# Graph attention on one core: a one-word memset behind each indirect transfer, and one-hots stored tile by node

**Profile.** How to read it: one execution, slowest core, us unless ns; L and a number is a source line. 1 busy time by engine, 2 the same in 40 slices (tenths; PEclk the granted TensorE clock), 3 DMA queues, 4 the chain that set the end, 5 groups by cost and what they waited for, 6 DMA issues and landing times. The chain is left out here.

```text
span 3292.2 us, 55395 instructions
## 1 busy us (share of the span) xinstructions
PE 2338.4 (71%) x15474; PEld 1789.8 (54%) x15475; DVE 1689.9 (51%) x4581; ACT 1046.9 (32%) x2249; POOL 1895.4 (58%) x1841
## 2 busy tenths in 40 slices
PE   5879988888888988898466655655666666666514
PEld 4766666566565665665355545545555555555513
DVE  6763343334343434333356555555655556656575
ACT  0002222222222222222244344444444444444403
POOL 4225565655666666666566666566556655556355
PEclk9998777777778778777656566677666666667655
DMA  4211111111111111111133333333333332323423
GB/s 176 56 42 48 50 43 46 42 49 43 50 44 50 43 50 43 43 50 42 41 82 84 85 87 81 82 82 82 82 82 82 84 85 79 83 81 83 56 46 91
DMA packets 143792, 217.95 MB, mean 66 GB/s; under 512 B 40177, under 2 KB 100511, under 8 KB 143485
## 3 DMA queue, kind: packets, MB, share of 16 engines
q0 software_dynamic: 70528, 133.75, 16.1%
q1 hardware_dynamic: 60203, 74.08, 8.1%
q10 hardware_dynamic: 13018, 9.60, 1.1%
HBM read 188.81 MB, written 28.48 MB: 66 GB/s over the span
## 5 line engine op out<-in xcount | busy, mean ns | idle before, releaser
L972 POOL DMA_INDIRECT attend_kv<-kv_rows,attend_rec x880 | 912.8, 1037 | 592.6 <-DMA attend_kv<-kv_rows,attend_rec 316.2
L672 POOL DMA_INDIRECT sorted_records<-rank_record,rank_row x832 | 814.2, 979 | 551.8 <-issue 230.3
L808 DVE TENSOR_TENSOR rank_picked<-rank_slot_ps,rank_hot_hi 128x416 f32<-128x416 f32 x104 | 93.2, 896 | 712.2 <-PE rank_slot_ps L746 437.8
L1023 PE MATMUL attend_sum_ps<-attend_wv,attend_hot 128*128 128x136 f32 x1760 | 413.5, 409 | 7.8 <-DVE attend_wv L1171 7.8
L1023 PEld LDWEIGHTS attend_sum_ps<-attend_wv,attend_hot 128*128 128x128 f32 x1760 | 375.0, 305 | 23.2 <-issue 8.8
L702 PE MATMUL rank_next_ps<-rank_hot_hi,rank_hot_lo 128*128 128x416 bf16 (+3 forms) x832 | 366.2, 598 | 0.0
L1118 ACT CAST attend_hot<-attend_hot_b 128x1024 f32<-128x1024 bf16 x110 | 223.4, 2031 | 406.3 <-remote 174.6
L1034 PE MATMUL attend_q_ps<-q,attend_hot_t 128*128 x2640 | 302.7, 272 | 0.6 <-issue 0.5
L1034 PEld LDWEIGHTS attend_q_ps<-q,attend_hot_t 128*128 128x128 bf16 x2640 | 244.1, 111 | 39.5 <-issue 1.5
L734 PE MATMUL rank_bias_ps<-rank_edges_t,w_eb 128*64 128x128 f32 x1664 | 232.7, 294 | 44.3 <-ACT rank_edges_t L772 30.9
L702 PEld LDWEIGHTS rank_next_ps<-rank_hot_hi,rank_hot_lo 128*128 128x128 bf16 x832 | 122.5, 147 | 250.7 <-issue 224.7
(11 more groups left out here) (261 smaller groups left out, 4154.5 us busy)
## 6 DMA issues: line engine op xcount, KB each, us to landing
rank_edges<-in_edge_attr SPq DMA_DIRECT2D x103, 512.0 KB
attend_kv<-kv_rows,attend_rec POOLq DMA_INDIRECT x880
sorted_records<-rank_record,rank_row POOLq DMA_INDIRECT x832
sorted_records<-prepare_blank POOLq DMA_DIRECT2D x8, 888.0 KB, 12.2
attend_rec<-sorted_records SPq DMA_DIRECT2D x110, 64.0 KB
merge_rows<-prepare_zero POOLq DMA_DIRECT2D x2, 1800.0 KB, 24.8
kv_rows<-prepare_kv_out ACTq DMA_DIRECT2D x9, 320.0 KB
finish_add<-merge_rows SPq DMA_DIRECT2D x1, 2880.0 KB, 14.4
```

Of the source, the lines that this page charges most:

```text
L672: pool.indirect_dma_start(rec_dram[:, :], bass.IndirectOffsetOnAxis(ap=row[:, u, t:t + 1], axis=0), record[:, u, t, :], None).then_inc(sca ...
L972: pool.indirect_dma_start(kv[:, v, t, :], None, kv_dram[:, :], bass.IndirectOffsetOnAxis(ap=rec[:, v, t, H + 2:H + 3], axis=0)).then_inc(k ...
L1023: mm = pe.matmul(sum_ps[:, bank, i * W:(i + 1) * W], hot[:, u, t, :], wv[:, u, t, :], start=True, stop=True)
```

**Starting point.**

| what | before |
|---|---|
| time, median of 3 runs | 3319.21 us (3301.23 to 3324.66) |
| profiled execution, its own time | 3293.91 us |
| its span | 3292.2 us |
| PE busy | 2338.4 us (71%) |
| GpSimd (POOL) busy | 1895.4 us (58%) |
| VectorE (DVE) busy | 1689.9 us (51%) |
| ScalarE (ACT) busy | 1046.9 us (32%) |
| 900 to 1500 us (in `rank`): PE, DVE, ACT, POOL busy of 600 us | 528.89, 232.31, 141.93, 365.86 |
| 1800 to 2400 us (in `attend`): PE, DVE, ACT, POOL busy of 600 us | 356.83, 346.04, 263.91, 368.89 |
| granted TensorE clock in those two stretches | 0.78, 0.66 |

**Reference program.**

```python
q = (x @ q_w.T + q_b).reshape(n, H, DH); k = ...; v = ...
scores = jnp.einsum('ehd,ehd->eh', q[row], k[col]) / jnp.sqrt(jnp.float32(DH))
scores = scores + edge_emb @ eb_w.T + eb_b
seg_max = jax.ops.segment_max(scores, row, num_segments=n)
exp_scores = jnp.exp(scores - seg_max[row])
seg_sum = jax.ops.segment_sum(exp_scores, row, num_segments=n)
attn = exp_scores / (seg_sum[row] + 1e-10)
out = jax.ops.segment_sum(attn[..., None] * v[col], row, num_segments=n).reshape(n, 128)
out = layernorm(x + out @ out_w.T + out_b)
```

**Change tried.** In both stages the wait for the first four transfers of the step goes. Behind each indirect transfer GpSimd writes one word of a small tile and raises the semaphore `paced`, and a step begins only when all memsets of the steps before it are done. In `rank` the one-hots are stored as [tile, node] in place of [node, tile]: TensorE and the picking product read them contiguously, and the compare that makes them reads its second operand repeated along the inner axis.

```diff
@@ rank @@
-        hot_lo = sb("hot_lo", [P, 2, P, G], BF16)
-        hot_hi = sb("hot_hi", [P, 2, BC, G], BF16)
+        hot_lo = sb("hot_lo", [P, 2, G, P], BF16)
+        hot_hi = sb("hot_hi", [P, 2, G, BC], BF16)
+        pace = sb("pace", [1, G], F32)
...
+                if not (first(k) and u == 0):
+                    pool.wait_ge(paced, G * s)
                 pool.wait_ge(rows_ready, s + 1)
                 pool.wait_ge(meta_kept, s + 1)
                 pool.wait_ge(bias_kept, s + 1)
                 pool.sem_inc(c["carrier"], 1)
                 for t in range(G):
-                    if t == G // 2:
-                        pool.wait_ge(scattered[u], 16 * G * k + 16 * t)
-                        pool.sem_inc(c["carrier"], 1)
                     pool.indirect_dma_start(rec_dram[:, :], bass.IndirectOffsetOnAxis(ap=row[:, u, t:t + 1], axis=0),
                                             record[:, u, t, :], None).then_inc(scattered[u], 16)
+                    pool.memset(pace[:, t:t + 1], 0.0).then_inc(paced, 1)
...
-                    mm = pe.transpose(turn_ps[:, t, :], hot_lo[:, u, :, t], c["identb"][:])
+                    mm = pe.transpose(turn_ps[:, t, :], hot_lo[:, u, t, :], c["identb"][:])
...
-                    mm = pe.matmul(table[:, t + 1:, :], hot_lo[:, u, :, t], bcast(hot_hi[:, u, :, t], 1, G - t),
+                    mm = pe.matmul(table[:, t + 1:, :], hot_lo[:, u, t, :], bcast(hot_hi[:, u, t, :], 1, G - t),
                                    start=False, stop=(t == G - 1))
...
-                    mm = pe.matmul(o, before[:, u, t, :], hot_hi[:, u, :, t], start=False, stop=True)
+                    mm = pe.matmul(o, before[:, u, t, :], hot_hi[:, u, t, :], start=False, stop=True)
...
                 dve.tensor_tensor(picked[:], slot_ps[:, 0:G * BC].rearrange("p (t b) -> p t b", t=G),
-                                  hot_hi[:, u].rearrange("p b t -> p t b"), ALU.mult).then_inc(picked_ready, 1)
+                                  hot_hi[:, u], ALU.mult).then_inc(picked_ready, 1)
...
-                    one_hots(dve, c, r, hot_lo[:, u], hot_hi[:, u], s + 2, hot_ready)
+                    tile_hots(dve, c, r, hot_lo[:, u], hot_hi[:, u], s + 2, hot_ready)
...
+def tile_hots(dve, c, r, hot_lo, hot_hi, s, hot_ready):
+    at = ds(s * G, G)
+    dve.tensor_tensor(hot_lo, bcast(c["iota_r"][:], 1, G), bcast(r["lo"][:, at], 2, P), ALU.is_equal)
+    dve.tensor_tensor(hot_hi, bcast(c["iota_r"][:, 0:BC], 1, G), bcast(r["hi"][:, at], 2, BC), ALU.is_equal).then_inc(hot_ready, 1)
@@ attend @@
+                if not start(k, v):
+                    pool.wait_ge(paced, G * s)
                 pool.wait_ge(rec_in[v], 16 * (k + 1))
                 pool.sem_inc(c["carrier"], 1)
                 for t in range(G):
-                    if t == G // 2:
-                        pool.wait_ge(kv_in[v], 16 * G * k + 16 * t)
-                        pool.sem_inc(c["carrier"], 1)
                     pool.indirect_dma_start(kv[:, v, t, :], None, kv_dram[:, :],
                                             bass.IndirectOffsetOnAxis(ap=rec[:, v, t, H + 2:H + 3], axis=0)
                                             ).then_inc(kv_in[v], 16)
+                    pool.memset(pace[:, t:t + 1], 0.0).then_inc(paced, 1)
```

More of the change, by code:

```diff
@@ L75, in build @@
             "iota": sb("iota", [P, P], F32), "iota_g": sb("iota_g", [P, P, G], BF16),
+            "iota_r": sb("iota_r", [P, P], BF16),
             "rown": sb("rown", [P, 1], F32), "ones": sb("ones", [P, P], F32),
@@ L221, in _ @@
             dve.tensor_copy(c["below"][:], c["belowf"][:])
+            dve.tensor_copy(c["iota_r"][:], c["iota"][:])
             dve.memset(c["w_eb"][:], 0.0).then_inc(w_eb_zeroed, 1)
@@ L625, in rank @@
         bias_ps = psum("bias_ps", [P, 512], F32)
+        paced = sem("paced")
         edges_in = [sem(f"edges_in{u}") for u in range(2)]
@@ L837, in _ @@
             for s in range(2):
-                one_hots(dve, c, r, hot_lo[:, s], hot_hi[:, s], s, hot_ready)
+                tile_hots(dve, c, r, hot_lo[:, s], hot_hi[:, s], s, hot_ready)
             dve.memset(record[:], 0).then_inc(table_ready, 1)
```

**Forecast.** GpSimd was taken to pace both long stages. Gains of 90 us in ranking, 50 from the shorter wait for row numbers and about 120 in attention made 260 us: predicted 3060 us, range 2960 to 3220.

**After the run.** The kernel now needs 14.5% more time.

The changed kernel takes 3792.62 us (median of 10, 3784.02 to 3796.55); the kernel before took 3315.03 us beside it (10 runs, 3299.71 to 3325.90). The ratio is 1.1445, 95% interval 1.142 to 1.147: 14% slower. The profiled execution spans 3797.9 us.

The account below looks back on a forecast made before the run.

Parts of the forecast that it names:

- GpSimd paces both stages, and the others keep up: Ranking and attention: GpSimd sets the pace at 13.1 and 13.7 us a step; the other engines mostly keep up.
- hold back a third of the attention's gain: Attention: VectorE, ScalarE and TensorE, handing on in a chain, hold back a third of the gain, leaving about 120 us.
- The removed wait is worth 2.1 and 2.9 us a step: GpSimd's wait for a step's first four transfers: removal saves 2.1 us a step in ranking, 2.9 in attention.
- A memset costs 0.1 to 0.2 us: GpSimd, both stages: eight one-word memsets at an estimated 0.1 to 0.2 us each add 0.8 to 1.6 us a step.
- The strongest way to end slower: Each memset brings its own 0.3 us issue gap, eight cost 3.2 us a step; about 3450 us; slower by over 1%: 0.08.
- The strided products drop from 3.3 to about 1 us: TensorE in ranking: eight products with strided one-hots drop from some 3.3 to about 1 us, giving over 2 us room.
- The compare loses 0.5 us, the picking product wins 0.3 us: VectorE in ranking: the one-hots' compare (694 ns) loses perhaps 0.5 us, the 900 ns picking product wins some 0.3 us.
- The wait for row numbers gets up to 80 us shorter: Ranking: part of GpSimd's 1.0 us a step wait for row numbers, up to 80 us, can go; 50 us counted.

**Why the prediction was wrong.**

**The main cause.** The kernel became 14% slower because the wait in the middle of each step had been the pause in which TensorE's semaphore increments, the signals that a result is ready, reached the other engines. Without it GpSimd makes its eight indirect transfers with 0.31 us between one and the next. From the third or fourth transfer on, most of TensorE's increments don't arrive, and they come together about 1.5 to 2 us after the last transfer's end; GpSimd's next step needs what the other engines make of them, and so it can't begin. In one step of ranking the last product of the slots was done at 819.32 us and its increment came at 825.67, 1.49 us after the eighth transfer's end. From there VectorE's chain to the row numbers and the start of the next transfer took 4.6 us more. GpSimd idled 6.1 us (median) before each step. With the wait put back and all else kept the ratio fell from 1.1445 to 1.031, and with a memset of 2.6 us in its place, and no wait for any transfer, to 1.041 (the time of the kernel before is 1). In the latter VectorE's idle time before the picking product with no releaser found fell from 949.7 to 11.0 us. The cleanest pair is two kernels on one chip, both with the new layout and without memsets, that differ by this wait alone: 3236.98 us with it, 3676.30 us (one run) without. So it is shown that the loss comes with the missing pause, and that GpSimd needn't wait for a transfer in it. Why a run of transfers holds back TensorE's increments isn't shown: the runs only show when.

Point by point:

1. *GpSimd paces both stages, and the others keep up.* True of the kernel before, but it didn't carry over. GpSimd had waited for the weighting only 3 times in 600 us, and the prediction took this as a property of the other engines' work. It was a property of their work with a pause of 1.9 to 2.6 us in every step. This is the step that failed: a wait was priced as idle time of the engine that waits, with the durations of all others held fixed. After its removal GpSimd waited 595.3 us for row numbers and 602.8 us for the weighting, in place of 103.6 and 33.4 us. The prediction had expected the other engines to hold back a third of the attention's gain, and nothing of ranking's.
2. *The removed wait is worth 2.1 and 2.9 us a step.* It went, as said: 214.2 and 316.2 us in all. Waits for other engines, 2.6 and 2.3 us a step larger than all the waits of before together, replaced it.
3. *A memset costs 0.1 to 0.2 us.* Too high: 88 ns, and the gap behind it is 0.22 us where a gap of 0.30 us stood, so a transfer still starts 1.27 us after the one before. What cost time, once the pause was back, seems to be another part of the change: the wait for the eighth memset before a step, some 0.7 us a step by the gaps in the trace. The memsets and this wait made the kernel with the pause back 115 us slower than the layout alone. The prediction had no term for it. In the changed kernel it hides in the idle time; taking memsets and wait out of it gave 1.130 in one run.
4. *The strongest way to end slower was a gap of each memset's own.* It wasn't there (0.01 us a transfer). The true way was not among those named.
5. *The strided products drop from 3.3 to about 1 us.* Right: the product of 416 columns went from 904 to 361 ns. *The compare loses 0.5 us, the picking product wins 0.3 us.* Right for the larger compare, 694 to 1226 ns, and for the picking product, 900 to 591 ns; the smaller compare, 370 to 585 ns, had been left out. *The wait for row numbers gets up to 80 us shorter.* With the layout alone it did, from 103.6 to 25.3 us, but GpSimd's transfers there took 854.5 us in place of 814.2, and the whole gained little: 0.9946 (0.9928 to 0.9963), some 16 us where 50 us had been set down. In the changed kernel TensorE's products end before the hold releases them, so their speed buys nothing, while the compares, 0.75 us longer, stand in the exposed 4.6 us. That the prediction dismissed the slower compares with "no matter" holds only as long as the wait is there.

What the trace of before could have told: VectorE had waited 274.4 us of 712.2 before the picking product, and 220.0 us of 239.8 before the last subtraction of the scores, for a releaser marked "remote" (the profile found none near enough), on a kernel with one core.

```profile
L808 DVE TENSOR_TENSOR rank_picked<-rank_slot_ps,rank_hot_hi 128x416 f32<-128x416 f32 x104 | 93.2, 896 | 712.2 <-PE rank_slot_ps L746 437.8 <-remote 274.4
L1262 DVE TENSOR_TENSOR attend_score<-attend_score,attend_seg_ps 128x64 f32<-128x64 f32 x110 | 24.1, 219 | 239.8 <-remote 220.0 <-PE attend_seg_ps L1060 19.4
```

The prediction passed over them: it asked which engine GpSimd waited for, not which signals were late. They were the same hold, in the kernel before: TensorE's increments came some 1.1 us late on average in ranking and 2.0 us in attention, and 3.7 and 2.6 us after the change. Of 483 increments of attention that were over 0.5 us late in the kernel before, 331 arrived in the gap before the fifth transfer, which the change closed.

Open is what exactly ends a hold. The first idea, that it lasts until the last transfer has landed, fell: with a gap of 1.1 us before the fifth transfer the kernel took 1.019 of the time before, and increments came in the middle of the run. Whether a hold depends on GpSimd's own work for a transfer or on what its landing does is open as well: the longer pauses also gave transfers time to land. In attention the gap of 1.1 us wasn't quite long enough for that, since landing increments of the fourth gather were recorded up to 1.7 us after its end (median of the last). With the wait before the seventh transfer in place of the fifth it took 1.021, though 1.08 or more had been expected; with that gap and the one of 1.07 us before each step increments were late by only 0.2 us on average in ranking and 0.8 us in attention.

**What to carry to other kernels.**

Before a wait is taken out, look at what gets through in it: list for each other engine the time between an instruction's end and the start of whoever waits for it, in and outside the wait. A waiter that starts microseconds after its releaser's row ended, with "remote" beside it on a single core, was a delayed signal here and not noise. Where several start together just after a run of GpSimd's transfers, ask whether that run sets their time. Where many indirect transfers follow each other and TensorE's results decide when the next batch can go, a short gap in the batch can be worth far more than it costs: here 0.92 us of a useless memset in each step, with all else of the change kept, was 1.019 against 1.1445.

**What the runs showed of the hardware that was not expected.**

- Increments of TensorE arrive late while GpSimd starts one indirect transfer 0.3 us after the end of another; those of VectorE and ScalarE have a median lateness of 0.01 us in ranking. In the attention stage of the changed kernel all 260 increments due during a step's fourth transfer were more than 0.5 us late, and 7 of 115 during its second.
- Only the increment is held, not the work: TensorE's increments for the `next` products (2808 columns) and the eight `same` products came within 0.23 us of the increment before them, at 825.82 to 825.93 us; by TensorE's rows these products take from 819.53 to 821.35 us. What was held came out one increment after another, 0.03 to 0.11 us apart.
- A gap of 0.3 us with a memset of 88 ns in it changes nothing; a gap of 1.1 us shortens the hold, one of 2.8 us all but ends it in ranking (0.2 us late on average).
- Where GpSimd waits for the increment of its own one-word memset, the gap before the next transfer is 1.07 us in ranking and 0.92 us in attention in place of 0.30.
- The first increment of a transfer's landing came 1.93 us after the transfer began on GpSimd (814.33 to 816.26 us). The Trainium skill (DMA: Bandwidth & Descriptors, "Anatomy of one DMA — SWDGE (gpsimd) path") gives about 2.0 us as the fixed cost of one such transfer. For this scatter the trace agrees; in attention the last recorded increment of a step's eighth gather came later, about 2.8 us after it began (median).
